# Macaron block (FFN, 16-head attention, FFN) on 2 x 1024 x 128: V and the squared norms of the first batch, and the order of the work beside the attention

### What is the reference?

```python
def fp4_quant_dequant(x):                      # blocks of 16 along the last dim
    scale = max(max|xb| / 6, 1e-12)
    return _GRID[searchsorted(_MID, |xb / scale|)] * sign(xb) * scale

def ffn(x):                                    # H = 128, I = 352
    h = silu(q(x) @ q(w_gate).T) * (q(x) @ q(w_up).T)
    return q(h) @ q(w_down).T

def attn(x):                                   # 16 heads of 8, L = 1024, rope on q and k
    q, k, v = rope(x @ W_q.T), rope(x @ W_k.T), x @ W_v.T
    return softmax(q k^T / sqrt(8)) v @ W_o.T

x = x + 0.5 * ffn(layernorm(x))
x = x + attn(layernorm(x))
x = x + 0.5 * ffn(layernorm(x))                # x: (2, 1024, 128) f32
```

### What does the change do?

In the head, ScalarE copies V out of PSUM for tiles 0 to 6, and the rope of a tile waits for that copy. The squares of the eight tiles of batch 0 each get a place of their own, and one reduction after the head replaces eight small ones. Beside units 4 to 7 the transposes of h and x (of the x of the next tile, into the fourth quarter of the bank) come in step 0 of the unit instead of steps 1 and 2, and VectorE makes the two copies before it copies the attention output. Beside units 0 to 7 the rope lies inside the quantisation and the norm's reduction behind it. The maxima of batch 1 are transposed in the ninth unit, into the other bank.

```diff
@@ d_rope
             v.wait_ge(qkv_ready, f + 1)
+            if f >= NS:
+                v.wait_ge(squares_ready, f - NS + 1)
+            if f < NT - 1:
+                v.wait_ge(v_copied, f + 1)
...
-            v.tensor_copy(V[:, (b * NT + t) * D:(b * NT + t + 1) * D], bank[:, 2 * D:3 * D]).then_inc(v_copied, 1)
+            if f >= NT - 1:
+                v.tensor_copy(V[:, f * D:(f + 1) * D], bank[:, 2 * D:3 * D]).then_inc(v_copied, 1)
...
+        def head_norms(v):
+
+            v.wait_ge(squares_ready, NT)
+            v.tensor_reduce(norms[:, 0:NT, :].rearrange("p t (q h) -> p (t q) h", q=2),
+                            squares[:, :, :].rearrange("p t (q d h) -> p (t q) h d", q=2, d=DH), AX.X,
+                            ALU.add).then_inc(norms_ready, NT)
+
         def d_squares(g, f, s):
             g.wait_ge(qk_ready, f + 1)
-            g.tensor_tensor(qk_sin[:, s, :], qk_cos[:, s, :], qk_cos[:, s, :], ALU.mult).then_inc(squares_ready, 1)
+            to = squares[:, f, :] if f < NT else qk_sin[:, s, :]
+            g.tensor_tensor(to, qk_cos[:, s, :], qk_cos[:, s, :], ALU.mult).then_inc(squares_ready, 1)
+
+        def v_copy(a, f, bank):
+            a.wait_ge(qkv_ready, f + 1)
+            a.copy(V[:, f * D:(f + 1) * D], bank[:, 2 * D:3 * D]).then_inc(v_copied, 1)
...
+        TURNED = QT
@@ vector, head
-                    None if last else lambda: a_normalise(v, t + 4, t + 3, 1 - k),
-                    None if first else lambda: d_norms(v, t - 1, t - 1, 1 - k)))
+                    None if last else lambda: a_normalise(v, t + 4, t + 3, 1 - k), None))
...
                 d_rope(v, 0, NT - 1, NT - 1, 1, ps[3][:, 1, :])
-                d_norms(v, NT - 1, NT - 1, 1)
@@ vector, beside_first
                 if u == 0:
+                    head_norms(v)
                     largest_norm(0)
...
+                if u >= TURNED:
+                    b_copy(v, c, s, b0)
+                    a_copy(v, p, p % 2, b0[:, 3 * P:4 * P])
                 if u:
                     copy_o(u - 1, (u - 1) % 2)
                     d_high(v, c - 1)
-                b_copy(v, c, s, b0)
+                if u < TURNED:
+                    b_copy(v, c, s, b0)
                 if u:
                     divide(u - 1)
-                c_normalise(v, p, c, s, b1, between=(lambda: a_copy(v, p, p % 2, b0), None))
+                c_normalise(v, p, c, s, b1, between=((lambda: a_copy(v, p, p % 2, b0)) if u < TURNED else None, None))
...
-                d_rope(v, 1, c - NT, c, s, b1)
-
-                def between():
-                    d_norms(v, c, c, s)
-                    if p == MIXED:
-                        largest_norm(1)
-                        choose(1, up_bank)
-
-                ab_quantise(v, p, p % 2, p + 1, (p + 1) % 2, between)
+                ab_quantise(v, p, p % 2, p + 1, (p + 1) % 2, lambda: d_rope(v, 1, c - NT, c, s, b1))
+                d_norms(v, c, c, s)
+                if p == MIXED:
+                    largest_norm(1)
 
             for u in range(UNITS):
                 beside_first(u)
             output(2, b0)
             d_high(v, B * NT - 1)
+            choose(1, b1)
@@ scalar, head
                 b_tanh(a, t + 1, 1 - k, ps[1 - k][:, 0, :])
+                if missing < 2:
+                    v_copy(a, t - 1, ps[2 + (1 - k)][:, 1, :])
                 b_copy(a, t, k, ps[k][:, 0, :])
@@ tensor, values
-                    if u == UNITS:
-                        pe.wait_ge(norm_top_ready, 2)
@@ tensor, beside_first
-                if st == 1:
+                if st == (0 if u >= TURNED else 1):
...
+                    if u >= TURNED:
+                        a_transpose(pe, p, p % 2, b0[:, 3 * P:4 * P])
                     b_transpose(pe, c, s, b0)
-                    if u:
-                        turn(u - 1)
+                if st == 1 and u:
+                    turn(u - 1)
                 if st == 2:
                     pe.wait_ge(qkT_ready, c)
                     b_down(pe, c, s, b1)
-                    a_transpose(pe, p, p % 2, b0)
+                    if u < TURNED:
+                        a_transpose(pe, p, p % 2, b0)
...
                 if st == 3:
+                    pe.wait_ge(hT_ready, 2 * p)
                     a_gate(pe, p, p % 2, b0)
...
                 if st == 7:
-                    if p == MIXED:
-                        norm_transpose(1, ps[2][:, (u - 1) % 2, :])
@@ tensor, beside_second
+                if step == UNITS * NT + 1:
+                    pe.wait_ge(qkT_ready, F2)
+                    norm_transpose(1, b1)
...
                 for p in at_phase(2 * step, 4):
                     c = p - 1
                     if c == F2:
-                        pe.wait_ge(qkT_ready, F2)
+                        pe.wait_ge(norm_top_ready, 2)
```

More of the change, by code:

```diff
@@ L133, in program @@
         norms = sb("norms", [P, B * NT, 2 * H])
+        squares = sb("squares", [P, NT, 2 * D])
         V = sb("V", [P, B * NT * D])
```

### What does the profiler show before the change?

The page is one execution under the profiler, slowest core; times in us unless marked ns, Lnnn a source line. Parts: engine busy times, 40 slices in busy tenths (PEclk is TensorE's granted clock), DMA queues, the critical chain, the costliest instruction groups (busy, mean ns, idle before and its releaser), DMA issues.

```text
span 443.7 us, 6626 instructions
## 1 busy us (share of the span) xinstructions
PE 370.3 (83%) x2191; PEld 152.0 (34%) x2191; DVE 298.6 (67%) x1031; ACT 280.1 (63%) x372; POOL 70.3 (16%) x157
## 2 busy tenths in 40 slices
PE   0275756879989999999999999999999999997673
PEld 0232423433233333333324333333333333433342
DVE  4989999964657566566483854576546755456895
ACT  1021212147877888788888888888889888881120
POOL 5011233231211121111211201010010100001100
PEclk9999688567999999999999999999999999997666
DMA  6000033434730230311303030000000010000000
GB/s 179 0 1 0 0 97 104 134 111 140 175 92 24 81 95 2 96 52 44 89 8 95 2 96 2 1 0 1 3 0 1 0 49 6 7 2 6 7 6 18
DMA packets 26416, 20.28 MB, mean 46 GB/s; under 512 B 3147, under 2 KB 21899, under 8 KB 26379
## 3 DMA queue, kind: packets, MB, share of 16 engines
q1 hardware_dynamic: 25803, 19.43, 15.2%
q10 hardware_dynamic: 576, 0.39, 0.4%
HBM read 10.37 MB, written 9.44 MB: 45 GB/s over the span
## 4 chain that ended last, share of the span: by engine, by line
PE 59%; DVE 27%; ACT 8%; issue 4%; DMA 1%; POOL 0%; DVEq 0%; ACTq 0%; POOLq 0%
PE ps L1154 21%; PE ps L1134 14%; ACT prob L970 7%; PE ps L343 5%; PE ps L297 4%; PE ps L300 4%; PE ps L378 3%; PE ps L332 2%; DVE bscale L230 2%; PE ps L1162 2%; DVE th L235 2%; DVE th L243 2%; DVE th L241 2%; DVE th L311 1%; DVE hq L247 1%
## 5 line engine op out<-in xcount | busy, mean ns | idle before, releaser
L970 ACT ACTIVATE prob<-ps 128x1024 f32<-128x1024 f32 x256 | 247.3, 1026 | 48.6 <-PE ps L1134 48.1
L1154 PE MATMUL ps<-prob,Vop 128*32 128x512 f32 x1024 | 138.3, 612 | 0.0
L1134 PE MATMUL ps<-Qop,Kop 32*128 32x512 f32 x512 | 90.7, 504 | 7.6 <-ACT prob L970 6.1
L1134 PEld LDWEIGHTS ps<-Qop,Kop 32*128 32x128 f32 x512 | 39.4, 184 | 127.0 <-ACT prob L970 115.0
L283 POOL TENSOR_TENSOR rstd<-moments,eps 128x1 f32<-128x1 f32 x48 | 9.2, 191 | 192.5 <-DVE moments L479 129.7
L343 PE MATMUL ps<-wdT,hT 128*128 128x128 f32 (+1 forms) x192 | 33.4, 315 | 6.3 <-ACT hT L214 6.3
L349 DVE SCALAR_TENSOR_TENSOR X<-ps,X 128x128 f32<-128x128 f32 x32 | 9.3, 290 | 41.3 <-PE ps L343 41.2
L297 PE MATMUL ps<-wguT,xT 128*128 128x352 f32 x64 | 32.1, 589 | 3.9 <-ACT xT L214 3.8
L1154 PEld LDWEIGHTS ps<-prob,Vop 128*32 128x32 f32 x1024 | 20.3, 108 | 37.0 <-issue 26.8
L214 ACT COPY xT<-ps 128x128 f32<-128x128 f32 x21 | 5.6, 267 | 43.2 <-PE ps L370 26.9
L343 PEld LDWEIGHTS ps<-wdT,hT 128*128 128x128 f32 (+1 forms) x192 | 26.8, 211 | 15.2 <-ACT hT L214 10.5
(11 more groups left out here) (92 smaller groups left out, 471.6 us busy)
## 6 DMA issues: line engine op xcount, KB each, us to landing
parts_dram<-partsT SPq DMA_DIRECT2D x64, 128.0 KB, 2.0
Kop<-parts_dram SPq DMA_DIRECT2D x64, 64.0 KB, 2.0
Qop<-parts_dram SPq DMA_DIRECT2D x48, 64.0 KB, 2.0
X<-x SPq DMA_DIRECT2D x2, 512.0 KB, 6.1
Qop<-parts_dram SPq DMA_DIRECT2D x4, 256.0 KB, 5.3
out<-X SPq DMA_DIRECT2D x1, 512.0 KB, 2.6
out<-X SPq DMA_DIRECT2D x8, 64.0 KB, 1.6
wgu_sb<-wgu SPq DMA_DIRECT2D x1, 352.0 KB
```

The costliest lines, as they stand in the source:

```text
L970: a.activation(prob[:, step % SLOTS, 2 * pr:2 * pr + 2, :], ps[pr][:, :, :], ACT.Exp, scale=SM_SCALE).then_inc(probs_ready, 1)
L1134: last = pe.matmul(ps[pr][:, q, :], Kop[r0:r0 + ROWS, b, st, k, :], Qop[r0:r0 + ROWS, b, half * QT:(half + 1) * QT, k, :], start=True, sto ...
L1154: last = pe.matmul(ps[2][32 * j:32 * j + 32, u % 2, :], Vop[u % 2][:, st, j, :], prob[:, step % SLOTS, j, :], start=(st == 0), stop=(st == ...
```

### How fast was the old version?

| what | value |
|---|---|
| median of 3 runs (lowest to highest) | 444.77 us (444.46 to 446.26) |
| the profiled execution, time and span | 445.5 us, 443.7 us |
| busy over the span: PE, DVE, ACT, POOL | 83%, 67%, 63%, 16% |
| 25 to 76 us: PE, DVE, ACT, POOL busy; granted clock | 30.97, 49.11, 9.78, 13.64 of 51 us; 0.87 |
| 76 to 90 us: PE and DVE busy; granted clock | 11.34, 13.00 of 14 us; 0.54 |
| 160 to 200 us: PE and DVE busy; granted clock | 38.20, 23.68 of 40 us; 1.00 |
| 200 to 245 us: PE and DVE busy; granted clock | 43.66, 26.12 of 45 us; 1.00 |
| copy of 128x128 from PSUM by ACT (L214, xT), mean | 267 ns |
| reduction of the squares (L416) in the head, DVE, mean | 567 ns |
| copy of V (L396) in the head, DVE, mean | 284 ns |

### What was predicted before the run?

The prediction took VectorE to bound the head (49.11 of 51 us) and TensorE the attention (43.66 of 45 us). It summed 444.8 - 0.9 (head) - 1.0 (attention) = 442.9 us, range 440.0 to 445.6.

### Did it help?

Change in run time: -1.0%.

The changed kernel took 441.19 us (440.09 to 441.48, five runs) against 444.77 us (444.46 to 446.26, five runs as well). The ratio is 0.990 with a 95% interval of 0.988 to 0.993, so it is 0.7 to 1.2% faster. Its profiled execution took 440.4 us, with a span of 438.6 us.

What follows compares the result with a forecast made beforehand.

Steps and rivals of the forecast that it cites:

- the attention term: Attention: earlier transposes, earlier copies and the choice moved into the ninth unit take away TensorE's idle time, 1 us counted.
- the earlier transposes: Attention: can only take away TensorE's idle time; part of the 1 us counted, with no size of their own.
- the later choice for batch 1: Attention, choice moved into the ninth unit: can only take away TensorE's idle time; part of the 1 us counted.
- The reductions of squares: Head: seven leave VectorE's steps, 0.23 to 0.35 us each, 1.6 to 2.4 us gained.
- ScalarE's copy of V: Head: rope waits about 0.35 us in perhaps five of seven steps, 1.7 us lost; saves at most 0.8 us, probably half.
- the head's net gain: Head, up to about 95 us: fewer reductions and copies less the rope's waits for V, some 0.3 to 1.5 us.
- The large reduction behind the head: Behind the head: 2 to 3 us, falls where VectorE waits for the attention's first steps, costs nothing.
- The way to slower: Head: V wait 0.5 us in seven steps, h copy delayed; units 4 to 7: output copy 0.5 us each; 447 us; slower 0.14.

### Why was the prediction right in its total and wrong in its largest term?

The prediction said 442.9 us, 440.0 to 445.6, the sum of 0.9 us in the head and 1.0 us beside the attention. The kernel took 441.19 us instead of 444.77 us, so 3.6 us were gained where 1.9 us were forecast. The total fell into the range because the range was wide; the largest part of the gain was not in the account.

**The main cause of the measured gain** is the order of VectorE's work beside units 1 to 3 of the attention. Before, VectorE stood idle (1.27 us in unit 1) until TensorE had finished the QKV projection, then did the rope, the whole quantisation and the copy of the attention output, for which TensorE waited. With the rope inside the quantisation, the block maxima and reciprocals fill that idle time, and VectorE comes 1.3 us earlier to the copy in unit 1. In the changed kernel units 1 to 3 took 56.00 us instead of 58.24 us. With the rope put back ahead of the quantisation they took 57.94 us and the whole kernel 443.46 us; with the rope moved as the only change to the kernel before they took 56.19 us and the kernel 443.18 us. TensorE's waits for VectorE in these units were 2.1 us before, none in the changed kernel, 1.7 us with the rope put back and 0.2 us with the rope moved alone.

**The step that failed: the attention term.** The prediction counted 1 us of TensorE's idle time for the earlier transposes, the earlier copies and the later choice for batch 1; the rope's new place beside the attention stood nowhere in its sum. The term was 3.5 us in the profiled execution, and the rope made 2 us of it, in units 1 to 3. The prediction had read TensorE's idle time in 160 to 200 and 200 to 245 us, which lie mostly in units 4 to 7. From 105 to 160 us TensorE was busy for 51.42 of 55 us, and the time to be won was there. That TensorE is the bound in the attention was true by the share of busy time and not by the chain of waits, which passed through VectorE once in each of these units.

**The earlier transposes** did what was foreseen (they took away idle time of TensorE), a little more than the 1 us counted: with them put back, units 4 to 7 took 75.65 and 75.68 us in two executions against 74.51 and 74.46 us. What had not been seen is that they need the rope's new place. With the transposes early and the rope late, units 4 to 7 took 76.15 us, more than the 75.81 us before the change, since TensorE then waited for statistics of VectorE (1.4 us in units 6 and 7). The later choice between the exponentials for batch 1 is a small part: with the transposes at their old steps unit 7 took 18.97 us against 19.12 us before, and 0.15 us is all that can be put down to it.

**The reductions of squares** were sized rightly: 0.23 to 0.35 us each, seven of them, 1.6 to 2.4 us. Where the chain has the same pieces in both kernels, a step from the statistics of one tile to those of the next took 8.20, 8.80 and 8.97 us in the kernel before, and 7.95, 8.44 and 8.63 us in the changed kernel with V copied by VectorE, whose head lacks nothing but these reductions: 0.25 to 0.36 us each. There the attention started at 93.09 us instead of 95.62 us, 2.5 us earlier. Some 0.6 us of this is the clock: the last tile's products before its statistics took 1.53 us at a granted clock of 0.59 before, and 0.95 us at 1.00 there. Two executions of the head of before also lie 0.6 us apart, so the size in all, some 2 us, is known no better than that. A row's mean of 567 ns would have said 4.0 us for seven.

**ScalarE's copy of V** was foreseen as a net loss, about 1.7 us of waits against 0.4 us saved. The chain has it in four of seven steps and not in five (in three in another execution), 1.9 us of idle time of VectorE in all. With V copied by VectorE again the attention started 1.0 to 1.4 us earlier than in five executions with the changed head, and the kernel took 439.06 us, against 441.19 and 440.10 us of the changed one in two other series. So the head's net gain of 0.3 to 1.5 us was met by 1.2 us in the first pair of profiles (1.1 to 2.2 us over all executions), made of some 2 us won and 1 us given back, with the clock in both. The waits appear where TensorE ran at 1.2 GHz: at a granted clock of 0.50 the projection took 1.29 us in each of those four steps, and ended after VectorE had finished quantising. The copy's own price on VectorE is 0.09 us, since it lies between the cosine product and the addition, which waits for the end of that product. By the Trainium skill's page "Perfetto Trace Analysis", section "DVE / Act Engine Instruction (TENSOR_ADD, Activation, etc)", a VectorE instruction's reported time runs until its last bytes are acknowledged. The trace agrees: each of these instructions starts before the one ahead of it has ended, and the copy, reported with 0.28 us, moves the addition by 0.09 us.

**The large reduction behind the head** was expected to take 2 to 3 us and to cost nothing. It took 3.6 us, and no cost of it shows: unit 0 took 20.48 us against 20.49 us (20.14 to 20.50 us over all executions, with and without it), with VectorE busy for 13.47 us instead of 9.71 us in it.

**The way to slower** that was named (a wait for V in every step, and earlier copies that hold back the copy of the attention output in units 4 to 7, 0.5 us each) was half there. The wait for V came in four steps. The copy of the output did come later in units 4 to 7, 1.65 to 1.74 us behind the start of the unit instead of 1.03 to 1.07 us, but TensorE did not wait for it: its transposes of that output began 2.42 to 2.48 us behind the start, where they had begun at 2.80 to 2.81 us. In units 1 to 3 this copy came 0.4 to 1.3 us earlier.

What stays open: the median fell by 1.5 us with the rope moved alone and rose by 2.3 us with it put back, where the units say 2.1 and 3.6 us. The changed kernel's medians from two series lay 1.1 us apart, so the units' times carry the attribution here, and the medians confirm its sign and rough size.

### What carries over to other kernels?

Follow the chain of waits through every stage before calling an engine the bound of it: TensorE at 93% here hid a path that left it once in each unit. When an engine with a fixed order stands idle for a result, put the independent first half of its next work ahead of the wait, and look at what comes last in that order, for that is what gets earlier. And before moving a small copy to an idle engine, compare what it adds between its neighbours' starts (0.09 us here) with the handover that the move puts into the path (0.4 us).

### What was not expected of the hardware?

The same work costs differently by what surrounds it. VectorE's reduction of block maxima (128x352) takes 0.52 us of the chain right behind the aggregation of statistics and took 0.40 us where a reduction of squares stood ahead of it, so in this stretch the removal of a 0.35 us piece returned 0.23 us; over whole steps it was 0.25 to 0.36 us.

One reduction over 128x2048 values, strided by its pattern, took 3.62 us, 1.77 ns a value:

```profile
L429 DVE TENSOR_REDUCE norms<-squares 128x256 f32<-128x2048 f32 x1 | 3.6, 3621 | 0.0
```

It is no cheaper than the small ones were on the path (eight at 0.35 us are 2.8 us); its whole worth is that it stands where VectorE has time. The Trainium skill's page "VectorE: DVE Perf Modes", section "The TRN2 errata — SBUF-src ops pay a fixed extra latency per instruction", says that many small tiles pay a fixed cost each and one large tile pays it once. By the summed durations of the rows the trace agrees (eight at 567 ns are 4.5 us against 3.6 us); by what they cost on the path it doesn't.

Where the rope lies inside the quantisation, GpSimd squares q and k while VectorE quantises, and both take longer. In unit 1 of the changed kernel:

```profile
117.17 0.83 POOL L436 TENSOR_TENSOR qk_sin<-qk_cos 128x256 f32<-128x256 f32 x1 [6.08 <-DVE qk_cos L404]
117.44 0.70 DVE L236 SCALAR_TENSOR_TENSOR xn<-xn,bscale_a 128x128 f32<-128x128 f32 x1
```

In units 1 to 7 the squares take 0.83 us and this first scaling of x behind the rope (128x128) 0.70 us; with the rope ahead of the quantisation, in the kernel before and in the changed one with the rope put back, they take 0.61 to 0.62 us and 0.27 to 0.29 us. So the move gives back about 0.4 us of VectorE's time in each unit, and this is part of why VectorE is busier after. Why the two slow each other down, no run here shows.

The granted clock of the head moved in stretches at 1.2 and 2.4 GHz that fell on other tiles in each kernel. From 25 to 76 us its mean was 0.87 before, 0.76 in the changed kernel, and 0.87 again with V copied by VectorE; from 76 to 90 us it was 0.54, 0.74 and 0.76.
